# Later convolution taps dealt in turn to VectorE and to ScalarE with GpSimd

**Profiler page.** One profiled execution on the slowest core, in us unless ns is written; L12 is line 12 of the kernel. 1 busy time (PEld: TensorE's weight loads), 2 busy tenths in 40 slices (PEclk: granted clock), 3 DMA queues, 4 the chain that ended last, 5 costly groups with the idle time before them and its releaser, 6 DMA issues.

```text
span 8432.1 us, 104053 instructions
## 1 busy us (share of the span) xinstructions
PE 7459.6 (88%) x30928; PEld 4325.0 (51%) x30928; DVE 6796.3 (81%) x7622; ACT 4777.5 (57%) x7638; POOL 6133.4 (73%) x3547
## 2 busy tenths in 40 slices
PE   7889898888988889988899888998888988889888
PEld 4555555455554555555555555554555555555554
DVE  6878888778887778877888778887778887788877
ACT  4555555555555555555555555555555555555654
POOL 4777777777777777777777777777777777677776
PEclk9999999999999999999999999999999999999999
DMA  3333443334333334333343333433334433344333
GB/s 139 115 114 132 140 143 118 121 123 143 141 123 116 132 131 146 127 124 121 133 141 137 122 118 128 143 133 126 115 130 140 143 118 121 123 143 140 124 122 120
DMA packets 493300, 1089.38 MB, mean 129 GB/s; under 512 B 30018, under 2 KB 293186, under 8 KB 427139
## 3 DMA queue, kind: packets, MB, share of 16 engines
q1 hardware_dynamic: 492674, 1081.95, 36.8%
HBM read 1045.93 MB, written 35.91 MB: 128 GB/s over the span
## 4 chain that ended last, share of the span: by engine, by line
PE 49%; issue 19%; DVE 12%; POOL 11%; ACT 9%; ACTq 0%; DVEq 0%; POOLq 0%; DMA 0%; SPq 0%
PE drive L577 12%; PE y L595 12%; PE bank L555 10%; DVE hbuf L944 8%; PE bank L494 7%; POOL hbuf L1067 6%; PE bank L478 5%; POOL u_mem L1119 3%; ACT dec L677 2%; DVE u_mem L902 2%; POOL v L1075 1%; PE bank L521 1%; ACT xnt L723 1%; DVE drive_v L932 1%; ACT L757 1%
## 5 line engine op out<-in xcount | busy, mean ns | idle before, releaser
L1067 POOL TENSOR_TENSOR hbuf<-hbuf,c_bc 128x1024 f32<-128x1024 f32 x2048 | 4825.2, 2363 | 2102.9 <-DVE hbuf L944 2100.8
L944 DVE TENSOR_TENSOR_SCAN hbuf<-dec,drive 128x512 f32<-128x512 f32 x2048 | 2485.4, 1214 | 1033.7 <-PE drive L577 529.3
L677 ACT ACTIVATE dec<-dt,a_neg 128x508 f32<-128x508 f32 x4096 | 2638.2, 712 | 606.2 <-DVE hbuf L944 589.0
L595 PEld LDWEIGHTS y<-ident,hbuf 128*128 128x128 f32 x16384 | 1974.0, 145 | 1107.9 <-issue 925.4
L944 DVE TENSOR_TENSOR_SCAN hbuf<-dec,drive_v 128x512 f32<-128x512 f32 x2048 | 2446.5, 1195 | 0.0
L577 PE MATMUL drive<-bd,vt 128*128 128x512 f32 x4096 | 2204.7, 621 | 117.3 <-DVE hbuf L944 111.9
L595 PE MATMUL y<-ident,hbuf 128*128 128x128 f32 x16384 | 2192.0, 278 | 101.8 <-POOL hbuf L1067 101.7
L478 PE MATMUL bank<-xnt,w_conv 128*128 128x512 f32 x2048 | 1110.4, 656 | 536.2 <-ACT u_mem L747 331.0
L932 DVE TENSOR_TENSOR drive_v<-v_ps,b_bc 128x512 f32<-128x512 f32 x2048 | 1425.3, 696 | 109.9 <-issue 25.5
L577 PEld LDWEIGHTS drive<-bd,vt 128*128 128x128 f32 x4096 | 778.7, 197 | 1061.3 <-issue 788.9
L494 PE MATMUL bank<-wzo,xnt 128*128 128x512 f32 x2048 | 1002.2, 602 | 42.7 <-DVE dt L915 42.5
(11 more groups left out here) (80 smaller groups left out, 4739.9 us busy)
## 6 DMA issues: line engine op xcount, KB each, us to landing
c_bc<-bc_dram SPq DMA_DIRECT2D x512, 1024.0 KB, 4.7
b_bc<-bc_dram SPq DMA_DIRECT2D x512, 512.0 KB, 3.8
wzo<-in_in_proj_wt SPq DMA_DIRECT2D x62, 1024.0 KB, 6.6
wzo<-in_out_proj_wt SPq DMA_DIRECT2D x62, 1024.0 KB, 7.0
xs<-in_x SPq DMA_DIRECT2D x64, 512.0 KB, 3.8
gate_bc<-gate_rows_dram SPq DMA_DIRECT2D x128, 256.0 KB, 5.4
x_res<-in_x SPq DMA_DIRECT2D x128, 256.0 KB, 4.6
out<-x_res SPq DMA_DIRECT2D x128, 256.0 KB, 3.3
```

The costliest lines, as they stand in the source:

```text
L595: mm = pe.matmul(y[:, kb, 2 * b + j], hbuf[:, i % HRING, b, n], ident[:], start=False, stop=end, is_transpose=True)
L677: nc.scalar.activation(dec[:, c % 2, :, n, 1:T], seq(dt[:, k % 4])[:, :, 1:T], ACT.Exp, scale=a_neg[:, k, 4 * nq + n:4 * nq + n + 1]).then ...
L944: dve.tensor_tensor_scan(flat(hbuf[:, i % HRING, half]), flat(dec[:, c % 2, 2 * half + j]), flat(drive_v[:] if half else drive[:, j]), 0.0 ...
L1067: nc.gpsimd.tensor_tensor(hbuf[:, i % HRING], hbuf[:, i % HRING], c_bc[:, s % 2, :, j:SEQS:2].rearrange("p n b t -> p b n t"), ALU.mult).t ...
```

**Starting point.**

| what | before |
|---|---|
| time, median of 3 runs (lowest to highest) | 8436.82 us (8429.5 to 8438.72) |
| profiled execution, time / span | 8433.9 / 8432.1 us |
| TensorE matmul busy | 7459.6 us (88%) |
| VectorE busy | 6796.3 us (81%) |
| ScalarE busy | 4777.5 us (57%) |
| GpSimd busy | 6133.4 us (73%) |
| mean granted clock of TensorE | 0.958 |
| GpSimd adds of the taps of the two gate_bc buffers (L1119) | 362.9 us in 310 |

**Reference program.**

```
ada = silu(c) @ ada_w.T + ada_b ; shift, scale, gate = split(ada)
xn  = layernorm(x) * (1 + scale) + shift
x_in, z = split(xn @ in_proj_w.T)
u[t] = silu(sum over j of conv_w[j] * x_in[t - 3 + j] + conv_b)      # t within one sequence
dt_r, B, C = split(u @ x_proj_w.T) ; dt = softplus(dt_r @ dt_proj_w.T + dt_proj_b)
h[t] = h[t-1] * exp(dt[t] * A) + dt[t] * u[t] * B[t] ; y[t] = sum over n of h[t] * C[t] + u[t] * D
out = x + gate * ((y * silu(z)) @ out_proj_w.T)
```

**Modification.** The tiles of the convolution are dealt out anew: GpSimd's path takes tiles 1, 3 and 5, VectorE's tiles 0, 2, 4, 6 and 7. The counts on the semaphores follow a tile's place in the list in place of its number, and the SiLU of each half of u now waits for the last VectorE tile and all GpSimd tiles of that half.

```diff
--- before.py
+++ after.py
@@ -94,8 +94,8 @@
     SILU_Z0, SILU_B, SILU_C = 5, END["conv", 3] + 4, END["conv", 7] + 3
     BD_AT = (END["bturn", 0] + 2, 60, 1, 5)
 
-    POOL_E = (0, 1, 2, 3, 4)
-    DVE_E = (5, 6, 7)
+    POOL_E = (1, 3, 5)
+    DVE_E = (0, 2, 4, 6, 7)
 
     def left_out(f, first, last):
         if f[0] == "gate":
@@ -734,13 +734,14 @@
             def all_taps(g, e, first):
 
                 b, used, n = fill_no(g, ("conv", e))
-                if e == 0 and first:
+                at = POOL_E.index(e)
+                if at == 0 and first:
                     act.wait_ge(s_gate_st, 16)
-                elif e == 0:
+                elif at == 0:
                     wait(act, s_oadd, upto(SEQS, g))
                     wait(act, s_out[0], upto(32, g))
                 else:
-                    wait(act, s_cadd, upto(3 * len(POOL_E), g, 3 * e))
+                    wait(act, s_cadd, upto(3 * len(POOL_E), g, 3 * at))
                 wait(act, s_filled, n + 1)
                 for j in range(3):
                     nc.scalar.activation(taps[j], bank[:, b], ACT.Copy, scale=conv_k[:, e, DC - 2 - j:DC - 1 - j])
@@ -748,11 +749,12 @@
                                      bias=conv_c[:, e:e + 1]).then_inc(s_free[b], 1)
 
             def silu_u(g, half):
-                if number(g) == -1 or half:
-                    b, used, n = fill_no(g, ("conv", KH * half + KH - 1))
-                    wait(act, s_free[b], used + 1)
+                end = KH * half + KH
+                by_dve = range(end) if number(g) == -1 else [e for e in DVE_E if e < end]
+                b, used, n = fill_no(g, ("conv", by_dve[-1]))
+                wait(act, s_free[b], used + 1)
                 if number(g) != -1:
-                    wait(act, s_cadd, upto(3 * len(POOL_E), g, 3 * (len(POOL_E) if half else KH)))
+                    wait(act, s_cadd, upto(3 * len(POOL_E), g, 3 * sum(e < end for e in POOL_E)))
                 t = u[1 - g[1]][:, half * KH:half * KH + KH]
                 nc.scalar.activation(t, t, ACT.Silu).then_inc(s_u, 1)
 
@@ -1114,7 +1116,7 @@
                     if j == 0:
                         wait(pool, s_free[b], used + 1)
                     else:
-                        wait(pool, s_cadd, upto(3 * len(POOL_E), g, 3 * e + j))
+                        wait(pool, s_cadd, upto(3 * len(POOL_E), g, 3 * POOL_E.index(e) + j))
                     acc = seq(u[1 - g[1]][:, e])[:, :, j + 1:T]
                     nc.gpsimd.tensor_tensor(acc, acc, seq(taps[j])[:, :, 0:T - 1 - j], ALU.add).then_inc(s_cadd, 1)
```

**Predicted.** The prediction took TensorE's waits for the one PSUM bank as the bound; 84 us from releases, about 105 from the clock and perhaps 30 from decays made about 217 us less: 8220 us, between 8060 and 8430.

**Outcome.** Faster: a run takes 4.3% less time than it did.

| what | before | after |
|---|---|---|
| time, median us (lowest to highest) | 8436.3 (8429.5 to 8438.72) | 8072.47 (8068.08 to 8085.9) |
| span of the profiled execution, us | 8432.1 | 8084.0 |
| TensorE matmul busy, us | 7459.6 | 7342.7 |
| VectorE busy, us | 6796.3 | 6919.9 |
| ScalarE busy, us | 4777.5 | 4674.8 |

The ratio after to before is 0.9573, 95% interval 0.9562 to 0.9584: 364 us less.

What follows compares the result with a forecast made beforehand.

Steps and rivals of the forecast that it cites:

- the terms of the sum: Whole run: 84 us from shorter releases, about 105 from the clock, perhaps 30 from earlier decays; together about 217 us less.
- TensorE's waits for the bank: Convolution stretch: all eight tiles share one PSUM bank, so TensorE idles 331.0 us for ScalarE's releases and 202.9 for VectorE's.
- the price of a VectorE release: Convolution tiles leaving by VectorE's taps: 3.3 us each, charged for four releases a group.
- GpSimd's three: Releases of the three tiles on GpSimd's path: 0.43 us each, within 14.5 us a group against 17.2.
- ScalarE's wait for GpSimd: Tap buffers: ScalarE may not overwrite them before GpSimd adds the previous tile; 264.1 us idle, 4.24 us after tile 1.
- the alternation: Order of convolution tiles: alternating paths gives GpSimd two tiles' time for its adds.
- The other wait of ScalarE that the forecast named: Ahead of tile 0: ScalarE no longer waits for the residual adds, 182.3 us.
- The clock's share: TensorE's granted clock: shorter waits spare about half of the slowed clock, about 105 us.
- The 30 us more for earlier decays: ScalarE's queue: freed of its waits, ScalarE hands over decays earlier, perhaps 30 us more gained.
- VectorE's two more tiles: VectorE in the convolution stretch: three passes of about 0.74 us per added tile, 4.4 us a group, fit its idle time.
- The way in which it could have ended slower: Alternating taps delay scans, VectorE releases grow to 5 us, 21.3 us a group, near 8560 us; chance of slower 0.18.

**Why the prediction was right on the side and short on the size.**

The forecast was 8220 us, between 8060 and 8430; the kernel took 8072.47. The side held, and the gain was 364 us where 217 were forecast (the terms of the sum, 84, 105 and 30 us, add up to 219).

The main cause of the outcome: the change ends two long waits of TensorE for the convolution's PSUM bank, and each had been made by what stood ahead in another engine's queue. After tile 1 the wait was about 4.2 us in 30 of the 31 groups, since ScalarE could not overwrite the tap buffers before GpSimd's last add of tile 0, which stood behind a multiply that itself waited for a scan. After tile 5 it was 6.3 to 6.4 us in 16 of the 31 groups and 4.6 to 4.8 us in the other 15, since ScalarE's SiLU with its two table loads stood ahead of tile 5's first tap and of the decays that VectorE's scans needed. In the changed kernel they are 0 and 2.17 us: tile 0 leaves by VectorE, so tile 1 finds the tap buffers free, and tile 5 leaves by ScalarE's own passes, after a SiLU that starts while TensorE still waits for the release of tile 4. Over the run the two waits fell from 132.8 to 0.6 us and from 170.8 to 67.4 us. Moving GpSimd's last add up, with the tiles dealt as before, took 8246.16 us against 8435.83; moving the SiLU behind tile 5's first tap, 8368.47 against 8434.49; both together 8141.46, which is 293 us less and some four fifths of what the change brought.

Point by point:

- That TensorE's waits for the bank bound this stretch was right: they fell from 533.9 to 314.4 us, and with the 116.9 us of busy time that the faster clock saved they make 336 of the 348 us of the span.
- The step that failed is the price of a VectorE release. The forecast divided VectorE's 202.9 us by two releases in each of 31 groups, took the 3.3 us for what VectorE costs, and charged it four times. That mean mixed 5.5 us on average at tile 5, where the SiLU stood in the way, with 1.03 us at tile 6, where nothing did. The forecast has no term for the SiLU. In the changed kernel VectorE's four releases cost 0.74, 1.15, 2.77 and 1.03 us in one group, 179.7 us over the run. GpSimd's three were priced at 0.43 us each, from the cheapest one seen; they cost 0, 2.17 and 2.17 us, 134.7 over the run. Together the releases came to 10.1 us a group (314.4 over 31), where 14.5 were forecast and 17.2 had been: 219.5 us less over the run, and not 84.
- That ScalarE's wait for GpSimd held tile 1 was right. That the alternation, by giving GpSimd two tiles' time, is what ends it does not hold: with GpSimd's path given tiles 1, 2, 3 and 5, three of them in a row, the kernel took 8036.55 us, and TensorE still did not wait after tile 1. The other wait of ScalarE that the forecast named, 182.3 us for the residual adds ahead of tile 0, did go, but TensorE's wait after tile 0 fell only from 34.7 to 26.2 us over the run.
- The clock's share came out near: 105 us forecast, 116.9 us less busy time of TensorE measured. This is in part luck, as the step from shorter waits to a spared clock does not hold in general: with the SiLU alone moved, 54 us of waits went and only 1 us of busy time with them. The 30 us more for earlier decays were not a gain of their own: the scans' wait for decays did fall, from 497.7 to 243.5 us, but the two sums above leave only 12 us of the span for all else.
- VectorE's two more tiles were absorbed, as forecast: it is busy 123.6 us longer, and no release became dearer by it than 1.15 us at tile 2 against 0.43.
- The way in which it could have ended slower, VectorE's releases growing to 5 us with the scans delayed, did not come about with this deal. With GpSimd's path given tiles 0, 1 and 4, as few as the changed kernel has, it ended slower, at 8494.41 us: the two old waits stayed, and the wait after tile 3, now released by VectorE, was 3.42 us where it had been 2.17.

The kernel after is 69 us below the one in which both the add and the SiLU were moved; 34 us of that are bank waits (314.4 against 348.0) and 34 us busy time of TensorE (7342.7 against 7376.6). By place, the waits after tiles 6, 5 and 0 are 23.0, 18.3 and 8.4 us shorter over the run in the changed kernel, and those after tiles 4 and 2 are 14.5 and 3.8 us longer. After tile 6 it is again the SiLU that counts: moved one unit later it delays tile 6's release in 18 of 31 groups.

One thing is left open: with GpSimd's path given tiles 1, 2, 3 and 5 the kernel is 36 us faster than the changed one although its bank waits are longer (328.7 against 314.4 us): its mean granted clock is 0.987 against 0.976, and why the slow clock comes less often was not tried.

**What to carry to other kernels.**

Before a mean wait is charged to an engine, list its single occurrences by place: waits of 4.6 to 6.4 us at one place and 1.03 us at another have a mean that describes neither, and the long one belonged to another engine's queue. When a shared bank is released late, look at what stands in the queue ahead of the releasing instruction, and at what that waits for in turn; moving one add and one SiLU was worth four fifths of what dealing out the work anew was. Look also at what the moved instruction now stands ahead of: the SiLU moved alone took 85 us from one wait and put 32 us on the next. Less work on the engine that seems full proves nothing by itself: a deal with as few GpSimd tiles as the change has was 0.72% slower than the kernel before.

**What the runs showed of the hardware.**

A long wait costs more than its own length. In a window around the wait after tile 1 in the kernel before (busy us and instructions of PE, PEld, DVE, ACT and POOL, then the granted clock and what the DMA moved):

```profile
4141.60:4151.90 10.30, 6.07 (x10) 2.87 (x11) 5.05 (x7) 6.69 (x11) 8.65 (x7) 0.67 0.37 133
```

TensorE stood still for 4.24 us, and the products after it ran at the lower level: a convolution product's instruction took up to 1222 ns in that group against 592 ns elsewhere, the levels of 1.2 and 2.4 GHz. But the clock does not follow from the sum of the waits: moving the SiLU alone took 54 us of waits away and left TensorE's busy time where it was (7458.4 against 7459.6 us). There the wait after tile 6 grew from 1.03 to 2.3 us in 25 of the 31 groups, and in each of these some of the products behind it ran at the lower level, while behind the 1.03 us of the kernel before none did. And with GpSimd's path given tiles 1, 2, 3 and 5 TensorE has 14 us more of bank waits than in the changed kernel and 81 us less busy time.

A table load on ScalarE took 1.28 us, and the next ACTIVATE started at once: the load at 4184.43 us ended at 4185.71, and the decays began at 4185.72. The Trainium skill, in "ScalarE: Activation LUTs", section "What ACT_TABLE_LOAD costs", states 1283 ns for the load and 1380 ns for a drain with it. The trace agrees on the load and shows no gap for a drain; the measurement decides, and the SiLU with its two loads held ScalarE for 6.3 us (4179.41 to 4185.71).

Tile 5's first tap had its data when the last products of the tile ended, at 4184.91 us (their row starts at 4183.89 and takes 1.02), but started at 4186.96, behind the SiLU, the load and two decays. The Trainium skill, in "Perfetto Trace Analysis", section "Tensor Engine Instruction (MATMUL, LD_WEIGHTS)", states that ScalarE, VectorE and GpSimd work strictly first in, first out; this trace agrees, with those 2.05 us, and with the 2.98 us for which GpSimd stood idle ahead of a multiply while the third add of tile 0 stood behind it.
